# Keeping attention values per token tile with the heads innermost

## The diff under test

The order inside `v_all` goes from (d, t, g) to (t, d, g): each token tile has a contiguous row of 512 values, the heads innermost. The moving columns of the compression (L694) were 128 contiguous values and become 16 runs of 8 values, 2048 bytes apart. The 64 weight columns of a value product (L1132) were 512 bytes apart and become 32 bytes apart. ScalarE's copy out of PSUM (L822) wrote 64 runs of 8 values, 512 bytes apart, and writes one contiguous row.

```diff
--- before.py
+++ after.py
@@ -111,7 +111,7 @@
     wk = [cut(f"wk{n}", W_K + 1024 * n, [KT, 2, 2, P], F32R) for n in range(2)]
     rot = cut("rot_sb", W_GU, [3, T])
     wcv = cut("wcv_sb", W_GU + 3072, [D, D])
-    v_by_d = v_all[:].rearrange("p t d -> p (t d)").rearrange("p (d t g) -> p d t g", t=TB, g=HKV)
+    v_by_d = v_all[:].rearrange("p t (d g) -> p t d g", g=HKV)
     wck = cut("wck_sb", W_GU + 7168, [BS, D])
     wv = [cut(f"wv{n}", W_GU + 11264 + 1024 * n, [KT, HKV * D], F32R) for n in range(2)]
     kv_in = sem("kv_in")
@@ -688,7 +688,7 @@
                     pe.wait_ge(wcv_in, 32)
                     pe.wait_ge(v_done, TB)
                     for d in range(D):
-                        xs = v_by_d[:, d].rearrange("p t g -> p (t g)")
+                        xs = v_by_d[:, :, d, :]
                         for r in range(2):
                             rows = slice(D * r, D * r + D)
                             ins = pe.matmul(ps[rows, 6, 0:P], wcv[rows, d, :], xs[rows], start=(d == 0), stop=(d == D - 1),
@@ -819,7 +819,7 @@
                     act.dma_start(wck[D * r:D * r + D], a["L0_attn_W_ck"].rearrange("(s d) n -> d s n", s=BS)).then_inc(wck_in, 16)
                 for t in range(TB):
                     act.wait_ge(v_ready, t + 1)
-                    act.activation(v_by_d[:, :, t, :], ps[:, 4 + t % 4, :].rearrange("p (g d) -> p d g", d=D), ACT.Copy).then_inc(v_done, 1)
+                    act.activation(v_by_d[:, t], ps[:, 4 + t % 4, :].rearrange("p (g d) -> p d g", d=D), ACT.Copy).then_inc(v_done, 1)
                 act.wait_ge(vc_ready, 1)
                 act.activation(vct.rearrange("p (g t) -> p t g", t=TB), ps[:, 6, 0:P].rearrange("p (t g) -> p t g", g=HKV), ACT.Copy).then_inc(vct_done, 1)
 
@@ -1130,7 +1130,7 @@
                     for cc in range(0 if first else 4, 4 if first else TJ):
                         for h in range(2):
                             ins = pe.matmul(ps[D * h:D * h + D, 6, (q % 2) * 2 * P:(q % 2 + 1) * 2 * P],
-                                            v_by_d[:, :, TJ * b + cc, g], pt[:, q % 2, cc, h, :],
+                                            v_by_d[:, TJ * b + cc, :, g], pt[:, q % 2, cc, h, :],
                                             start=(cc == 0), stop=(cc == TJ - 1), skip_group_check=True)
                     if not first:
                         ins.then_inc(pv_done, 1)
```

## What the kernel has to compute

```python
v = (x @ W_v).reshape(B, T, HKV, D).transpose(0, 2, 1, 3)
vb = v[:, :, :nb * BS].reshape(B, HKV, nb, BS * D)
vc = jnp.repeat(vb @ W_cv, N_REP, axis=1)          # compressed values
out_c = jnp.einsum('bhtn,bhnd->bhtd', a_c, vc)
vx = jnp.repeat(v, N_REP, axis=1)
out_s = jnp.einsum('bhts,bhsd->bhtd', a_s, vx)     # full attention
out_w = jnp.einsum('bhts,bhsd->bhtd', a_w, vx)     # window attention
...
out = (stacked * gates[:, :, None, :, None]).sum(axis=3).reshape(B, T, H * D)
return out @ W_o
```

## Where the time went without the edit

| what | value |
|---|---|
| time, median of 3 runs | 2189.67 us |
| profiled execution, its own time | 2186.47 us |
| profiled execution, span | 2184.7 us |
| PE matmul busy | 2098.1 us, 96% of the span, 14945 records |
| PE weight load (PEld) busy | 1689.8 us, 77% |
| DVE / ACT / POOL busy | 78% / 65% / 54% |
| L1132 MATMUL x4096 | 520.3 us busy, 0.6 us idle before it |
| L1132 LDWEIGHTS x4096 | 426.5 us busy, 225 ns mean, 43.6 us idle before it, put down to "issue" |
| 680 to 2075 us (attention) | PE busy 1392.88 of 1395 us |

### One profiled run, no edit

One profiled execution on the slowest core, in us unless ns is written; L12 is line 12 of the kernel. 1 busy time (PEld: TensorE's weight loads), 2 busy tenths in 40 slices (PEclk: granted clock), 3 DMA queues, 4 the chain that ended last, 5 costly groups with the idle time before them and its releaser, 6 DMA issues. The chain is left out here.

```text
span 2184.7 us, 40259 instructions
## 1 busy us (share of the span) xinstructions
PE 2098.1 (96%) x14945; PEld 1689.8 (77%) x14945; DVE 1705.3 (78%) x2756; ACT 1429.0 (65%) x2482; POOL 1189.7 (54%) x1431
## 2 busy tenths in 40 slices
PE   6899998999959999999999999999999999999988
PEld 5688886877737888888788788888888888888767
DVE  8777776188848888888888888888888888888555
ACT  2344442223348888888888888888888888888543
POOL 1000003244426777777777778777777777777500
PEclk7899999999978999999999999999999999999999
DMA  4000008444441121212121222122121212121265
GB/s 121 1 1 1 1 0 189 106 157 182 176 155 40 58 76 50 79 50 79 55 74 55 70 59 74 55 70 63 62 67 57 72 57 72 55 74 50 88 210 180
DMA packets 118258, 171.60 MB, mean 79 GB/s; under 512 B 34097, under 2 KB 44721, under 8 KB 117937
## 3 DMA queue, kind: packets, MB, share of 16 engines
q1 hardware_dynamic: 101136, 150.16, 22.2%
q10 hardware_dynamic: 16928, 18.88, 2.8%
HBM read 111.25 MB, written 57.74 MB: 77 GB/s over the span
## 5 line engine op out<-in xcount | busy, mean ns | idle before, releaser
L1226 DVE TENSOR_REDUCE nmax<-ps 128x1 f32<-128x1024 f32 x512 | 624.4, 1219 | 218.5 <-PE ps L1106 218.3
L1169 ACT ACTIVATE prob<-ps,nmax 128x1024 f32<-128x1024 f32 x512 | 578.8, 1138 | 11.7 <-DVE wl L1229 9.9
L1177 ACT ACTIVATE pt<-ps 128x512 f32<-128x512 f32 x768 | 428.2, 596 | 213.7 <-PE ps L1117 213.7
L1117 PEld LDWEIGHTS ps<-ident_sb,prob 128*128 128x128 f32 x4096 | 439.5, 141 | 115.1 <-issue 92.7
L1117 PE MATMUL ps<-ident_sb,prob 128*128 128x128 f32 x4096 | 522.1, 279 | 0.7 <-ACT pt L1177 0.7
L1132 PE MATMUL ps<-pt,v_all 128*64 128x256 f32 x4096 | 520.3, 396 | 0.6 <-DVE o_t L1257 0.6
L1132 PEld LDWEIGHTS ps<-pt,v_all 128*64 128x64 f32 x4096 | 426.5, 225 | 43.6 <-issue 43.6
L1106 PE MATMUL ps<-k_hi,qa 64*128 64x512 f32 x2048 | 395.6, 422 | 24.3 <-POOL k_lo L1324 14.3
L789 POOL TENSOR_TENSOR rope_ab<-rope_tu 128x1024 f32<-128x1024 f32 x40 | 95.7, 2396 | 438.0 <-DVE rope_tu L884 436.4
L1106 PEld LDWEIGHTS ps<-k_hi,qa 64*128 64x128 f32 x2048 | 194.8, 186 | 139.7 <-issue 53.8
L1308 POOL TENSOR_TENSOR prob<-prob,wl 128x192 f32<-128x192 f32 (+1 forms) x512 | 282.6, 584 | 10.0
(11 more groups left out here) (140 smaller groups left out, 2999.8 us busy)
## 6 DMA issues: line engine op xcount, KB each, us to landing
qf<-q_scr SPq DMA_DIRECT2D x256, 128.0 KB, 2.8
q_scr<-rope_ab SPq DMA_DIRECT2D x32, 512.0 KB, 3.1
c_scr<-c_st ACTq DMA_DIRECT2D x32, 512.0 KB, 2.7
c_sb<-c_scr SPq DMA_DIRECT2D x64, 256.0 KB, 3.0
r_sb<-r_scr SPq DMA_DIRECT2D x128, 128.0 KB, 2.9
o_scr<-o_t SPq DMA_DIRECT2D x64, 256.0 KB, 2.0
o<-o_scr SPq DMA_DIRECT2D x64, 256.0 KB, 3.0
k_scr<-rope_ab SPq DMA_DIRECT2D x8, 512.0 KB, 7.8
```

The lines of the kernel that those rows point to most:

```text
L1117: ins = pe.transpose(ps[:, t_bank(v, half), (cc % 4) * P:(cc % 4 + 1) * P], prob[:, v % NU, cc * P:(cc + 1) * P], ident[:])
L1169: act.activation(prob[:, u % NU], ps[:, s0:s0 + 2, :].rearrange("p a n -> p (a n)"), ACT.Exp, bias=nmax[:, u % NU:u % NU + 1], accum_out=s ...
L1177: act.activation(pt_view(v, half), t_view(v, half), ACT.Copy).then_inc(t_taken1[0] if half else t_taken0, 1)
L1226: dve.tensor_reduce(nmax[:, u % NU:u % NU + 1], src, X, ALU.max, negate=True).then_inc(max_done, 1)
```

## Forecast, written ahead of the run

TensorE was taken as the limit where the change acts. The sum was 2189.67 us + 0.2 for the compression - 0 to a few us for the weight loads: likeliest 2189 us, range 2177 to 2195 us.

## Measured

Change in run time: -0.38%.

The kernel takes 2181.45 us after the change (median of 6 runs, 2179.21 to 2182.86) against 2189.43 us before (6 runs, 2187.52 to 2190.89). The ratio is 0.9962, with a 95% interval of 0.9951 to 0.9974: 8.0 us faster, between 5.7 and 10.7 us (0.0026 and 0.0049 of 2189.43).

The account below looks back on a forecast made before the run.

Parts of the forecast that it names:

- TensorE sets the pace in the attention: Attention: TensorE is the limit, no gap stands between its bursts, so anything won or lost in 4096 value records reaches the end.
- The compression loses at most 0.2 us: Compression's moving columns in runs of eight: at most 0.2 us, as the key compression's 256 records take 14.4 against 14.2 us.
- ScalarE's contiguous copies change nothing: ScalarE's copies, now writing one contiguous row: 598 ns each, waiting 35.6 us for TensorE, so nothing follows.
- The load lies nearly hidden under the moving columns: Value records: moving stream explains 0.115 of 0.1225 us; the remaining 0.0075 us x 4096 = 31 us bounds the gain.
- The load itself changes little: Value products' weight load: little change expected, since neither stride puts two columns side by side; no row prices it.
- The way to faster: Value records: the 7.5 ns left are the strided load; half back gives 2174 us; chance of over 0.2% faster 0.25.
- The way to slower: Loads 32 bytes apart disturb moving stream or previous load: about 5 ns a record, 20 us, 2210 us; over 0.2% slower: 0.15.

## Review

### Why the prediction held, and which step of it failed

Forecast were 2189 us, within 2177 to 2195 us, most likely no change, with a chance of one quarter for faster. Measured were 2181.45 us: inside the range, but faster by 8.0 us (ratio 0.9962, 0.9951 to 0.9974), which the prediction had thought less likely than no change. That the range holds the result is partly luck: the cost that fell is not the one that the prediction had left open.

The main cause: the weights of the attention's value products load faster when their 64 columns lie 32 instead of 512 bytes apart (median 196 against 222 ns), and in each of the 256 bursts of eight value products (sixteen records, which start in pairs, one record each of two matmuls) the loads of the two opening matmuls are waited for. A burst shrank by about 24 ns, 6.2 us in all. With only the weight addresses changed the kernel took 2180.52 us against 2188.12; with everything but the weight addresses changed, 2188.79 us; with the weight columns of the two opening matmuls of each burst kept 512 bytes apart and those of the other six put 32 bytes apart, 2188.58 us against 2188.32, no gain.

- TensorE sets the pace in the attention, and what is won in its value bursts reaches the end: right. It was busy for 1392.88 of 1395 us, and bursts shorter by 6.2 us came back as 6.4 us from the first transpose of the attention to the last (666.7 to 2067.5 us before, 668.4 to 2062.8 after).
- The compression loses at most 0.2 us with runs of eight, because the key compression reads such runs at the same price: right. It took 14.2 us before and after.
- ScalarE's contiguous copies change nothing: right, 598 and 599 ns.
- The load lies nearly hidden under the moving columns: right for the six later matmuls of a burst, wrong for the two that open it. The step that failed was to divide the burst by sixteen, 1.96 us to 0.1225 us a record, and to compare that mean with half of what 512 moving columns take. The steps in the burst are not even: 352 ns from the first pair to the second, 216 ns from each later pair to the next. The 216 ns a pair, 108 ns a record, don't follow the load (with twelve of sixteen loads shortened the burst kept its 1.96 us), and the 115 ns that the prediction set against the mean were above them. The table of the profile before held a hint that a burst opens differently: 43.6 us of idle time of the weight loads before this group, in 255 gaps, about 0.17 us each. The gaps themselves didn't shrink (43.7 us after); they show that the first loads start only with the burst.
- The load itself changes little, since neither stride puts two columns side by side: wrong by 26 ns a load. No row of the profile before priced it, and the prediction said so. The Trainium skill would have led the same way: its page "SBUF — State Buffer", section "Door 1: The DMA port swizzle (why `[64,N]` ≈ `[32,N]`)", lets every access that crosses to a new 16-byte line pay a penalty and names no further price of distance. Read so, f32 columns 32 and 512 bytes apart would load alike; the trace has 196 against 222 ns.
- The way to faster was named, as 7.5 ns to be had in each record and a price of 2174 us if half came back. The direction was right, the mechanism wasn't: 24 ns once a burst, not 3.75 ns in each of its sixteen records.
- The way to slower, loads 32 bytes apart that get in the way of the moving columns or of each other, didn't come: the later pairs kept their 216 ns.

What is not explained to the last microsecond: 6.2 us are seen in the bursts, 8.0 us in the medians. The difference is inside the interval (5.7 to 10.7 us).

### What to carry to other kernels

A mean over a burst hides its first member: look at the first step of the burst by itself (352 ns here, against 216 ns later), since there the weight load may have nothing to lie under, and multiply what it costs by the number of bursts. The scores of this kernel open in the same way, 337 ns for the first step against some 234 ns for the next ones; whether a load is waited for there wasn't tested. To know which of two changed access patterns pays, change only the addresses that one of them reads and leave the instructions alone; the pair "this one only" and "all but this one" settles it. When two parts together give more than the whole (here 7.3 us with only the opening matmul of each burst moved to 32 bytes, 3.7 us with all but it, and 7.6 us with all), look for something that acts as one and was cut through: here the two matmuls that load side by side.

### What the runs showed of the hardware

- The time of a weight load depended on the distance of its columns, though neither distance makes them neighbours: 64 f32 columns 512 bytes apart took 222 ns, 32 bytes apart 196 ns. Other distances weren't run. The Trainium skill ("TensorE: Matmul & The Clock Gate", section "LDWEIGHTS (loading the stationary operand)") lets the number of columns alone set it. The trace disagrees, with these two times for the same 64 columns.
- The loads of the two matmuls that open a burst run side by side, and they were slow only when both had their columns 512 bytes apart: 218 and 219 ns then, 193 and 200 ns with 512 bytes in one and 32 in the other, 196 and 194 ns with 32 in both. With 512 bytes in both, moving one of them by 256 bytes changed nothing. Why is open.
- ScalarE's exponentials went with the number of loads in a burst that read columns 512 bytes apart: 1138 ns with sixteen, 1133 ns with fourteen, 1119 ns with four, 1112 ns with none. Only TensorE's weight addresses differed between these kernels' attention stages, so TensorE's reads and ScalarE's work touch each other in some way; here it cost no time at the end, since the kernel was no faster with four such loads (1119 ns) and had the whole gain with fourteen (1133 ns).
